# Attention with row maxima computed ahead: maxima tiles planned in slots over the steps, products one block behind

## What was changed

- The tiles of a unit are no longer bound to four to a slot. Where a unit and the head of the next one have fewer tiles than the steps of the unit before, they are cut into equal slots for all of these steps, instead of full slots and empty ones.
- The first unit of each attention takes a rise for both row groups of every row: 16 rises instead of 8 in the opening. The first unit of three chunks keeps 2 of its 6 rises.
- In units with two chunks the diagonal tiles come first in each row.
- The keys of the last causal unit are loaded into spare columns of key buffer 1, once the last unit of more than two chunks that uses that buffer is done, instead of after a buffer of the last units comes free.
- The products run one step behind the scores instead of two; probs has two buffers instead of three; the sums of a unit are taken at step 1 of the next one instead of step 2.
- Because the columns of part_max that a unit writes now differ, VectorE clears part_max once for each unit.

```diff
-AHEAD = 4
+HEAD = 16
-NPROBS = 3
+NPROBS = 2
...
+    def place_keys(self):
...
+            if self.causal and u == len(self.units) - 1:
+                b = 1
+                free = max(v for v in range(u) if self.units[v][1] > 1 and self.k_of[v][0] == b)
+                self.k_loads.append((g, b, 0, BANK, BANK, free))
+                self.k_of.append((b, sum(load[1] == b for load in self.k_loads), 0))
+                continue
...
+    def order_tiles(self):
...
+        head, body = self.slots_of(0, HEAD // 4, None)
+        opening = head + body
...
+        for u in range(1, NU):
+            more = HEAD if u + 1 < NU else 0
+            total = tiles_of(u) - HEAD + more
+            if total < 4 * self.blocks[u - 1] - HEAD or (total < 4 * self.blocks[u - 1] and more):
+                bodies[u] = round(self.blocks[u - 1] * (tiles_of(u) - HEAD) / total)
+                heads[u + 1] = self.blocks[u - 1] - bodies[u]
...
+        for u in range(1, NU):
+            mine = [(u, slot, False) for slot in parts[u][1]]
+            if u + 1 < NU:
+                mine += [(u + 1, slot, n == 1) for n, slot in enumerate(parts[u + 1][0])]
+            mine += [(u, ([], []), False)] * (self.blocks[u - 1] - len(mine))
...
-            pairs = self.pairs_of(u)
-            if u > 0:
-                free = self.blocks[u - 1] - self.blocks[u]
-                for n in range(free):
-                    pairs.insert(AHEAD + (n + 1) * (len(pairs) - n - AHEAD) // (free + 1) + n, ([], []))
...
+    def slots_of(self, u, heads, bodies):
+        c = self.units[u][1]
+        chunks = c + 1 if self.causal else NC
+        rows = [(r % 4, r // 4) for r in range(8)]
+        if u == 0:
+            tiles = [(*r, kc, i) for r in rows for kc in (RISE, 0, *range(2, chunks)) for i in range(2)]
+            tiles = [tiles[n:n + 4] for n in range(0, len(tiles), 4)]
+            return [(four[0:2], four[2:4]) for four in tiles[:heads]], [(four[0:2], four[2:4]) for four in tiles[heads:]]
+        if chunks > 2:
+            eights = 2 * chunks if bodies is None else HEAD // 8
...
+        if chunks == 2:
+            tiles = [tile for r in rows for tile in ((*r, 1, 0), (*r, 0, 1), (*r, 0, 0), (*r, 1, 1))]
+        else:
+            tiles = [(*r, 0, i) for r in rows for i in range(2)]
+        left = len(tiles) - HEAD
+        return self.cut(tiles[:HEAD], heads), self.cut(tiles[HEAD:], left // 4 if bodies is None else bodies)
...
+    def cut(self, tiles, count):
+        slots = []
+        for n in range(count):
+            mine = tiles[len(tiles) * n // count:len(tiles) * (n + 1) // count]
+            slots.append((mine[:2], mine[2:]))
+        return slots
...
+                if u + 2 < NU:
+                    nc.vector.memset(part_max[u % 2][:, :, :], NEG).then_inc(parts_set, 1)
...
-                if u > 0 and kb == 2:
+                if u > 0 and kb == 1:
                     take_z(u - 1)
...
-                if s >= 2:
-                    products(s - 2)
+                if s >= 1:
+                    products(s - 1)
```

More of the change, by code:

```diff
@@ L453, in __init__ @@
             self.units = [(g, c) for g in range(NG) for c in range(NC)]
+        self.blocks = [4 * (c + 1) if causal else NT for g, c in self.units]
+        self.steps = [(u, kb) for u in range(len(self.units)) for kb in range(self.blocks[u])]
+        self.first_step = [sum(self.blocks[:u]) for u in range(len(self.units) + 1)]
+        self.place_keys()
+        self.order_tiles()
+    def place_keys(self):
         self.k_loads = []
@@ L462, in __init__ @@
                 held[b] = g
-                self.k_loads.append((g, b, c + 1 if causal else NC, last_use))
+                chunks = c + 1 if self.causal else NC
+                first = 0 if chunks > 2 else BANK
+                self.k_loads.append((g, b, first, first, (chunks + 1) * BANK - first, last_use))
             b = held.index(g)
[L465 to L468, removed]
+            self.k_of.append((b, sum(load[1] == b for load in self.k_loads), BANK))
+    def order_tiles(self):
+        NU = len(self.units)
+        slots = []
+        head, body = self.slots_of(0, HEAD // 4, None)
+        opening = head + body
+        slots += [(0, slot, False) for slot in opening]
+        parts = [None] * (NU + 1)
+        heads = [HEAD // 4] * (NU + 1)
+        bodies = [None] * (NU + 1)
+        tiles_of = lambda u: 4 * self.blocks[u]
+        for u in range(1, NU):
[5 more added lines that the diff above has]
+        for u in range(1, NU):
+            parts[u] = self.slots_of(u, heads[u], bodies[u])
+        slots += [(1, slot, n == 1) for n, slot in enumerate(parts[1][0])]
+        start = len(slots)
+        for u in range(1, NU):
+            mine = [(u, slot, False) for slot in parts[u][1]]
+            if u + 1 < NU:
+                mine += [(u + 1, slot, n == 1) for n, slot in enumerate(parts[u + 1][0])]
+            mine += [(u, ([], []), False)] * (self.blocks[u - 1] - len(mine))
+            assert len(mine) == self.blocks[u - 1]
+            slots += mine
         self.stream = []
@@ L472, in __init__ @@
         self.turn_at = []
-        self.done_at = []
-        self.begun_at = []
         after, before = [], []
-        for u in range(len(self.units)):
-            pairs = self.pairs_of(u)
-            if u > 0:
-                free = self.blocks[u - 1] - self.blocks[u]
-                for n in range(free):
-                    pairs.insert(AHEAD + (n + 1) * (len(pairs) - n - AHEAD) // (free + 1) + n, ([], []))
[L482 to L490, removed]
+        pending = {}
@@ L491, in __init__ @@
+        for u, (first, second), turn in slots:
+            for tiles in (first, second):
+                if tiles is second and turn:
                     self.turn_at.append(len(self.stream))
                     self.stream.append((u - 1,))
[L493 to L498, removed]
@@ L499, in __init__ @@
-        start = len(self.pairs_of(0)) + AHEAD
-        self.opening = after[start]
-        self.before = [before[start + s] if start + s < len(before) else len(self.stream) for s in range(len(self.steps))]
-        self.after = [after[start + s + 1] if start + s + 1 < len(after) else len(self.stream) for s in range(len(self.steps))]
-        self.reduced = [sum(x not in self.rises for x in range(e + 1)) for e in range(len(self.stream))]
[L505 to L523, removed]
@@ new lines, in order_tiles @@
+                for qt, pr, kc, i in tiles:
+                    if kc == RISE:
+                        pending[u, qt, pr, i] = len(self.rises)
+                        self.rises.append(len(self.stream))
+                    elif kc == 0 and (u, qt, pr, i) in pending:
+                        self.based_on[len(self.stream)] = pending[u, qt, pr, i]
+                    self.stream.append((u, qt, pr, kc, i))
+                (after if tiles is first else before).append(len(self.stream))
+        last = len(self.stream)
@@ new lines, in order_tiles @@
+        self.turn_at.append(last)
+        self.stream.append((NU - 1,))
+        raised = lambda counts: [n + (n == last and (m == 0 or counts[m - 1] == last)) for m, n in enumerate(counts)]
+        after, before = raised(after), raised(before)
+        at = lambda counts, n: counts[n] if n < len(counts) else len(self.stream)
+        self.opening = after[start]
+        self.before = [at(before, start + s) for s in range(len(self.steps))]
+        self.after = [at(after, start + s + 1) for s in range(len(self.steps))]
@@ new lines, in order_tiles @@
+        of = lambda u: [e for e, entry in enumerate(self.stream) if entry[0] == u and len(entry) > 1]
+        self.begun_at = [of(u)[0] for u in range(NU)]
+        self.done_at = [of(u)[-1] + 1 for u in range(NU)]
+        self.reduced = [sum(x not in self.rises for x in range(e + 1)) for e in range(len(self.stream))]
+        self.base_of = {n: e for e, n in self.based_on.items()}
+    def slots_of(self, u, heads, bodies):
+        c = self.units[u][1]
+        chunks = c + 1 if self.causal else NC
+        rows = [(r % 4, r // 4) for r in range(8)]
[5 more added lines that the diff above has]
+            eights = 2 * chunks if bodies is None else HEAD // 8
+            upper, lower = ([(*r, kc, i) for r in rows for kc in range(chunks)] for i in range(2))
+            lower = [tile for tile in lower if tile[:2] not in rows[:eights] or tile[2] > 1]
+            slots = []
+            for n, r in enumerate(rows[:eights]):
+                a, d, f, h = upper[4 * n:4 * n + 4]
+                e, g = lower[2 * n:2 * n + 2]
+                slots += [([a, (*r, RISE, 1)], [(*r, 0, 1), d, e]), ([f, g], [h])]
+            rest = [tile for pair in zip(upper[4 * eights:], lower[2 * eights:]) for tile in pair]
+            return self.cut_ahead(slots, heads), slots[4:] + self.cut(rest, bodies or 0)
+        if chunks == 2:
[4 more added lines that the diff above has]
```

(39 more changed lines are left out.)

## What the kernel has to compute

```python
# attention 0: the mask comes after the softmax
qk = jnp.einsum('bhqd,bhkd->bhqk', q, k) / np.sqrt(s)
p = jax.nn.softmax(qk, axis=-1)
p = p * jnp.triu(jnp.ones((s, s)), k=0)
z = jnp.einsum('bhqk,bhkd->bhqd', p, v)
...
# attention 1 (keys and values shared by 4 heads, rotary)
scores = jnp.einsum('bqhd,bkhd->bhqk', q, k) * HD ** (-0.5)
probs = jax.nn.softmax(jnp.where(causal, scores, finfo.min), axis=-1)
attn = jnp.einsum('bhqk,bkhd->bqhd', probs, v)
...
# attention 2
score = jnp.einsum('bhqd,bhkd->bhqk', Q, K) / jnp.sqrt(d) - NEG * (1.0 - causal)
attn = jnp.einsum('bhqk,bhkd->bhqd', jax.nn.softmax(score, axis=-1), V)
```

## Baseline

| | before |
|---|---|
| time, median of 3 runs | 2621.33 us (2616.67 to 2623.15) |
| the profiled execution's own time | 2619.61 us |
| its span | 2617.6 us |
| TensorE matmuls busy | 2235.2 us (85%) |
| VectorE busy | 1773.8 us (68%) |
| ScalarE busy | 1517.4 us (58%) |
| GpSimd busy | 361.0 us (14%) |
| mean granted TensorE clock | 0.898 |

### Its profile

One profiled execution on the slowest core, in us unless ns is written; L12 is line 12 of the kernel. 1 busy time (PEld: TensorE's weight loads), 2 busy tenths in 40 slices (PEclk: granted clock), 3 DMA queues, 4 the chain that ended last, 5 costly groups with the idle time before them and its releaser, 6 DMA issues. The chain is left out here.

```text
span 2617.6 us, 40655 instructions
## 1 busy us (share of the span) xinstructions
PE 2235.2 (85%) x14536; PEld 1008.3 (39%) x14544; DVE 1773.8 (68%) x3947; ACT 1517.4 (58%) x2345; POOL 361.0 (14%) x562
## 2 busy tenths in 40 slices
PE   4599999999994499999976996799999768979797
PEld 2344433444332143333333442333333334734473
DVE  5688888888834578787744555787778368437643
ACT  1068888888882028887742221188876533943592
POOL 3100000000000200011120002000011224303330
PEclk8589999999997659999987997599999888989897
DMA  4510200000000531010100003420101024613560
GB/s 155 100 30 7 33 8 11 13 7 13 4 4 2 133 49 27 11 29 15 29 17 1 0 0 109 62 36 12 28 12 27 21 80 155 216 35 129 169 186 17
DMA packets 78881, 130.26 MB, mean 50 GB/s; under 512 B 16496, under 2 KB 38768, under 8 KB 77168
## 3 DMA queue, kind: packets, MB, share of 16 engines
q1 hardware_dynamic: 75392, 117.62, 17.4%
q10 hardware_dynamic: 3312, 10.33, 1.4%
HBM read 53.13 MB, written 15.20 MB: 26 GB/s over the span
## 5 line engine op out<-in xcount | busy, mean ns | idle before, releaser
L794 ACT ACTIVATE att_probs<-psum 128x1024 f32<-128x1024 f32 (+3 forms) x1152 | 1035.1, 959 | 244.7 <-PE psum L846 242.8
L736 DVE TENSOR_REDUCE att_part_max<-psum 128x1 f32<-128x512 f32 x1312 | 840.8, 685 | 167.5 <-PE psum L828 165.4
L828 PE MATMUL psum<-k_rows,att_q_rows 64*128 64x512 f32 (+3 forms) x2304 | 739.5, 489 | 100.8 <-DMA att_q_rows<-q_pieces 60.5
L828 PEld LDWEIGHTS psum<-k_rows,att_q_rows 64*128 64x128 f32 x2304 | 350.9, 197 | 653.4 <-DVE att_part_max L736 279.3
L846 PE MATMUL psum<-att_q_rows,k_rows 64*128 64x512 f32 (+3 forms) x2304 | 453.0, 416 | 27.9 <-ACT att_probs L794 18.0
L871 PE MATMUL psum<-att_probs,v_aug 128*9 128x512 f32 (+3 forms) x3712 | 432.2, 539 | 0.5 <-POOL att_probs L674 0.3
L780 ACT ACTIVATE att_rise<-psum 128x512 f32<-128x512 f32 x240 | 144.4, 602 | 309.0 <-PE psum L828 275.4
L846 PEld LDWEIGHTS psum<-att_q_rows,k_rows 64*128 64x128 f32 x2304 | 237.2, 190 | 177.7 <-ACT att_probs L794 160.7
L733 DVE CUSTOM_DVE_ANT_0 att_masked<-psum,mask_max_sb 128x128 bf16<-128x128 f32 (+3 forms) x512 | 232.8, 485 | 54.7 <-PE psum L828 52.8
L725 DVE CUSTOM_DVE_ANT_0 att_rise<-psum,att_rise 128x512 f32<-128x512 f32 x240 | 166.1, 692 | 78.1 <-PE psum L828 49.1
L674 POOL TENSOR_SCALAR_AFFINE_SELECT att_probs<-att_probs 128x256 f32<-128x256 f32 x256 | 102.5, 406 | 800.3 <-ACT att_probs L794 797.7
(11 more groups left out here) (256 smaller groups left out, 2138.4 us busy)
## 6 DMA issues: line engine op xcount, KB each, us to landing
lproj_swapped<-lproj_other SPq DMA_DIRECT2D x128, 128.0 KB, 2.1
k_rows<-k_pieces SPq DMA_DIRECT2D x48, 320.0 KB, 10.9
latt_k<-local_k_T SPq DMA_DIRECT2D x32, 384.0 KB, 3.0
att_q_rows<-q_pieces SPq DMA_DIRECT2D x168, 64.0 KB
lproj_table<-in_tables SPq DMA_DIRECT2D x16, 512.0 KB, 4.2
latt_q<-local_q_T SPq DMA_DIRECT2D x32, 256.0 KB, 2.4
latt_v_seen<-local_v_tok SPq DMA_DIRECT2D x64, 128.0 KB, 2.4
latt_v_seen<-local_v_tok SPq DMA_DIRECT2D x32, 256.0 KB, 2.4
```

Of the source, the lines that this page charges most:

```text
L736: nc.vector.tensor_reduce(column, ring[e % NRING][:, 0:w], AX.X, ALU.max).then_inc(ring_free, 1)
L794: nc.scalar.activation(probs[s % NPROBS][:, pr, :, at:BANK], st[pr][:, :, at:BANK], ACT.Exp, scale=scale).then_inc(st_free, 1)
L828: nc.tensor.matmul(ring[e % NRING][:, 0:w], q_rows[u % NQ][rows, pr, qt * P:(qt + 1) * P].bitcast(F32R), k_rows[b][rows, pr, (kc + 1) * BA ...
```

## Expected

The prediction took VectorE to bound the openings and TensorE to be nearly the limit where unit lengths change. Its terms, 9 + 6 + 6 - 2 = 19 us off, gave 2602 us, between 2586 and 2617 us.

## On the chip

Run time went down by 1.7%.

The kernel with the change took 2575.67 us (median; 2571.95 to 2578.91), beside 2620.66 us for the kernel before on the same chip: 0.9829 of the time before, 95% interval [0.9811, 0.9848], 45 us less. The profiled execution took 2576.25 us.

The account below looks back on a forecast made before the run.

Parts of the forecast that it names:

- The keys of the last unit: Last causal unit, both causal attentions: TensorE's two waits for the key transfer, 9.5 us, vanish; about 9 us off.
- Even slots instead of full and empty ones: Steps where unit lengths change: TensorE nearly at its limit, 5.6 us idle; 3 us per causal attention, 6 us together.
- The openings: Three VectorE-bound openings: rises replace 8 reductions, 5 us each, less 3 us more idling; 2 us each, 6 us in all.
- The products one step behind move no work: Products against scores: the shorter lag gains nothing, since the scores already wait for the same exponentials; no us priced.
- The clearing of part_max: VectorE: the added clearing costs a little, estimated at 2 us in all.
- The step that failed: List of what can change the end: keys, openings, steps where unit lengths change; 9, 6 and 6 us off.
- A second step: Pricing of the last causal unit's keys by TensorE's 9.5 us in two waits: about 9 us off.
- The strongest way to the other side: Diagonal steps: products wait for GpSimd's masks, 0.15 us in some 190 steps, 29 us, giving 2631 us; slower: chance 0.09.

## Afterwards

### Why the prediction was wrong

The prediction said 2602 us, 19 us less; the kernel became 45 us shorter. The direction was right; the sum held less than half of the gain. No single part makes it. What makes the kernel faster is that four causes of waiting in TensorE's order of instructions are gone, each seen by putting one part back alone: the late load of the last keys, the largest (11.5 us), full and empty slots instead of even ones (5.4 to 7.5 us by the trace of the causal attentions), the order of the diagonal tiles (5.8 us) and the transposition of the last maxima ahead of the next scores (6.5 us). The last two are near the noise of the whole time, but each shows in the steps that it touches. The prediction priced the first two; it had no term for the other two, nor for the clock, which falls around the first and the last.

- **The keys of the last unit: right cause, too small.** The prediction took the two waits for these keys, 9.5 us together, as the price. No wait for these keys is left after the change. Moved alone in the kernel before they gave 9 us, with a wide scatter; put back alone in the changed kernel they cost 11.5 us, and 13.6 us by the trace of the two attentions, 8.6 us in units 12 and 13 of the third for a wait of 5.8 us. Before, this was one line of TensorE's timeline in the third attention:

```profile
2055.05 0.83 PE L871 MATMUL psum<-att_probs,v_aug 128*9 128x384 f32 x8
2060.62 0.47 PE L828 MATMUL psum<-k_rows,att_q_rows 64*128 64x128 f32 x2 [4.74 <-DMA k_rows<-k_pieces]
```

  From 2055.88 to 2060.62 us no product and no score ran either. The Trainium skill ("TensorE: Matmul & The Clock Gate", section "The mechanism") says that matmuls start and end in the order of the program; these rows agree.

  Beyond the bare wait comes the clock. Unit 13 stands behind the wait; this is it with the late load put back, and in the changed kernel (stretch, us, then busy us of TensorE, its weight loads, VectorE, ScalarE and GpSimd, granted clock, DMA share, GB/s):

```profile
2035.70:2046.55 10.85, 10.65 (x65) 4.02 (x63) 7.15 (x33) 5.58 (x10) 3.20 (x8) 0.63 0.05 9
2025.42:2033.87 8.45, 7.78 (x65) 3.49 (x63) 7.25 (x36) 5.58 (x9) 3.22 (x8) 1.00 0.06 12
```

  The same matmuls took 2.4 us more at the lower clock, with waits of 0.2 us in all in the unit.
- **Even slots instead of full and empty ones: right.** The prediction allowed 6 us because TensorE was shown nearly always busy there. With full and empty slots again the causal attentions took 2.8 and 2.6 us more, and their units 1 to 11, which scatter least, 3.7 and 3.8 us.
- **The openings: too large, on a small term.** The prediction expected 6 us from more rises (a rise is a part of a tile that ScalarE prepares, so that VectorE makes one reduction of two): in each opening 5 us of VectorE's work spared, less 3 us more waiting for ScalarE. The openings became 0.95, 1.25 and 1.24 us shorter, 3.4 us. In the third, VectorE's work fell from 41.38 to 36.50 us, as priced, and its idle time grew by 3.6 us: the mechanism held, the wait was a little larger.
- **"The products one step behind move no work": right in total, for a reason that was not given.** Alone it left the time at 0.9993. Inside it are two effects. Most of the long units become 0.2 to 0.5 us shorter, in the first attention because ScalarE's copy of the sums leaves a step that also holds a rise (moving the tiles of the first attention by one step against its steps, with the products still two behind, brought the same, 2.9 us over 13 units). Most of the short units, whose steps have no rises, become 0.2 to 0.3 us longer.
- **The clearing of part_max:** the prediction took 2 us off for it. It is 42 writes of 0.11 us on VectorE; no run has it alone.
- **The step that failed:** the list of what the change moves, which the prediction took as complete after the keys, the openings and the spreading. The new order of tiles in units of two chunks was in the diff and in the list of the change, and got no price: with the old order alone the kernel took 2581.55 us instead of 2575.67, units 8 and 9 of each causal attention 20.3 instead of 19.2 us. Nor did the one line that lets the last transposition wait one step, which stands in the code and not in the list: with it back in the step of the last tiles the kernel took 2585.42 us (6.5 us more by the ratios to the kernel before), and the last step of unit 13 3.63 instead of 2.06 us; unit 14 behind it ran at a granted clock of 0.60 and 0.62 instead of 1.00 and took 1.6 and 2.1 us longer. A second step was sized too small: the keys were priced at TensorE's idle time alone, 9 us, and cost 11.5 us with the slow clock behind them.
- **The strongest way to the other side did not come.** It had the products wait 0.15 us for GpSimd's masks in each of 190 steps, 29 us, a price that no row of the kernel before gives. In the whole changed kernel TensorE's products wait 2.3 us for GpSimd in the causal attentions and 0.9 us in the first.

The four parts and the openings make 5.4 + 13.6 + 6.2 + 7.3 + 3.4 = 35.9 us by the traces (each part's undoing summed over the attentions that it touches), of 44.3. About 3 us more are the long units of the first attention, some 2 us each the long units of the causal ones (units 1, 2, 4 and 5 became 0.3 to 0.8 us shorter each); against it, unit 0 of each attention took 0.7 to 0.9 us longer, by no more than its scatter. Some 3 us stay open. That parts undone one by one nearly add up is no proof that they are independent; the lag was not undone inside the changed kernel, nor was the larger number of rises.

### What to carry to other kernels

Where one engine issues in order for several pipelines, price each instruction that can wait by what stands behind it, not by its own idle time, and look at the granted clock of the stretch behind the wait; then read the diff for every change of order, also the small ones, and ask of each which wait it moves. A busy share above 90% on such an engine can hide short waits (TensorE was shown busy 409.3 of the third attention's 437.8 us before): look at step times, which repeat to about 0.02 us here, and compare the odd step with the even one. Periodic side jobs of one engine, such as a copy each unit and a rise every second step, should be laid so that they never meet.

### What the runs showed of the hardware

- A wait can cost more than itself, because the clock falls around it. Over units 12 to 15 of the third attention the mean granted clock was 0.72 of full before, where TensorE stood 4.74 us for keys, 0.83 with the keys loaded late again in the changed kernel, and 0.95 after. With a mean of 0.63, so partly at 1.2 instead of 2.4 GHz, unit 13 behind that late load took 10.85 us instead of 8.45, with 0.2 us of waits in it. The Trainium skill ("TensorE: Matmul & The Clock Gate", section "HAM oscillation — how this bites in real kernels") describes a matmul kernel whose waits for DMA bring the clock down before each next group; these rows agree.
- The clock also fell without such a wait. With the keys loaded early alone in the kernel before, unit 12 of the second attention ran at a mean granted clock of 0.70 and took 11.59 us, unit 12 of the third at 1.00 and 8.97 us, with no wait for keys in either and none above 0.5 us ahead of them. What brought it down there stays open; one profile of these units can be 2.6 us off for that reason.
- A copy and a rise of 0.6 us each between two pairs of exponentials made the step 2.78 us; a step with the rise alone took 2.30 us and one with the copy alone 2.59 us.
